# Where the last experts' weights are centred, and how the last stage of the program is ordered and filled

### Which function is being tuned?

```python
logits = xt @ w_g                                  # 2048 tokens, 8 experts
top_v, top_i = jax.lax.top_k(logits, 2)
probs = softmax of the two
exp_rank = running place of each choice within its expert; places over 640 are dropped
exp_batches = einsum('tec,td->ecd', sec_mask, xt)  # 8 experts x 640 rows
h = gelu(einsum('ecd,edf->ecf', exp_batches, c_fc))
exp_out = einsum('ecf,efd->ecd', h, c_proj)
out = cb_weight @ exp_out                          # each token: its two choices, weighed
return layernorm(x + out)
```

### What was edited?

1. The centring of `moe_out` leaves VectorE. GpSimd does it, by halving sums in a spare part of `lent`, before its scatter of the third group.
2. `rank` is split: `label` (the weights and numbers of the rows) runs apart from it, ahead of `count` at the end, and in the f attention the two stand in successive steps.
3. Rows are turned and copied one expert further ahead: those of expert e + 2 ahead of the second product of e.
4. The second product goes tile by tile through two banks: each tile of 128 rows is weighed on its own and sent when it is weighed; before, the five tiles were weighed in two parts, of 3 and 2.
5. In the last norms the mean of group g is taken after the sums of group g + 1.
6. `stay_awake` is called at six more places of the last stage: 4, 2, 6, 8, 64 and 24 matmuls.

```diff
+        means = lent[:, 2 * SEQ * ROW:2 * SEQ * ROW + 256].rearrange("p (f n) -> p f n", f=SLICES)
...
+            def centre_out():
+                pool.wait_ge(S("moe_in1"), 32)
+                for e in range(EXPERTS):
+                    w = moe_out[:, e, :, :]
+                    pool.tensor_tensor(means[:, :, 0:64], w[:, :, 0:64], w[:, :, 64:128], ALU.add).then_inc(S("halved"), 1)
+                    n = 64
+                    while n > 1:
+                        n //= 2
+                        pool.wait_ge(S("halved"), e * 8 + 7 - n.bit_length())
+                        ins = pool.tensor_tensor(means[:, :, 0:n], means[:, :, 0:n], means[:, :, n:2 * n], ALU.add)
+                        ins.then_inc(S("halved"), 1)
+                    pool.wait_ge(S("halved"), e * 8 + 7)
+                    pool.tensor_scalar(means[:, :, 0:1], means[:, :, 0:1], -1.0 / D, None, ALU.mult).then_inc(S("halved"), 1)
+                    pool.wait_ge(S("halved"), e * 8 + 8)
+                    pool.tensor_tensor(w, w, means[:, :, 0:1].broadcast_to([128, SLICES, D]),
+                                       ALU.add).then_inc(S("out_centred"), 1)
+                    pool.wait_ge(S("out_centred"), e + 1)
...
+                    if l and g + 1 == GROUPS:
+                        centre_out()
...
-                    pool.wait_ge(S("weighted"), GROUPS * EXPERTS + e * 2 + (1 if c < 3 else 2))
+                    pool.wait_ge(S("weighted"), GROUPS * EXPERTS + e * CHUNKS + c + 1)
...
+            stay_awake(4, 4)
             pe.wait_ge(S("res6"), GROUPS)
             pe.matmul(ps[:, CENTRE[6], :], W("center"), res6[:, :], start=True, stop=True).then_inc(S("centred"), 1)
+            stay_awake(4, 2)
             pe.wait_ge(S("squared"), LAST + 1)
             pe.matmul(ps[:, MEAN[6], :], W("mean"), sq[:, :], start=True, stop=True).then_inc(S("var"), 1)
+            stay_awake(4, 6)
             turn_rows(GROUPS - 1)
+            stay_awake(4, 8)
             count(GROUPS - 1)
+            stay_awake(4, 64)
...
             def down(e):
 
                 pe.wait_ge(S("gelu"), UPS + (e + 1) * SLICES)
-                if e:
-                    pe.wait_ge(S("weighted"), GROUPS * EXPERTS + 2 * e)
                 for c in range(CHUNKS):
+                    n = e * CHUNKS + c
+                    if n >= 2:
+                        pe.wait_ge(S("weighted"), GROUPS * EXPERTS + n - 1)
                     for f in range(SLICES):
-                        mm = pe.matmul(ps[:, 6 + c // 3, c % 3 * D:(c % 3 + 1) * D],
-                                       hidden[e % 2][f][:, c * L:(c + 1) * L], moe_out[:, e, f, :],
+                        mm = pe.matmul(ps[:, 6 + n % 2, 0:D], hidden[e % 2][f][:, c * L:(c + 1) * L], moe_out[:, e, f, :],
                                        start=(f == 0), stop=(f == SLICES - 1))
-                    if c == 2 or c == CHUNKS - 1:
-                        mm.then_inc(S("down"), 1)
+                    mm.then_inc(S("down"), 1)
 
             pe.wait_ge(S("moe_in1"), 32)
-            pe.wait_ge(S("weights_centred"), 2 + EXPERTS)
+            pe.wait_ge(S("out_centred"), EXPERTS)
             turn_places(0)
             up(0)
+            turn_places(1)
             for e in range(EXPERTS):
                 if e + 1 < EXPERTS:
-                    turn_places(e + 1)
                     up(e + 1)
+                if e + 2 < EXPERTS:
+                    turn_places(e + 2)
                 down(e)
 
             for g in range(GROUPS):
@@ -917,17 +947,20 @@
                 elif g == 2:
                     pe.wait_ge(S("gelu"), UPS + EXPERTS * SLICES)
                 pe.matmul(ps[:, g, :], W("center"), x5[:, (g + 1) * TOK:(g + 2) * TOK], start=True, stop=False)
-            for g in range(GROUPS):
-                pe.wait_ge(S(f"landed{g}"), 48)
-                for t in range(SEQ):
-                    for k in range(2):
-                        mm = pe.matmul(ps[:, g, t * L:(t + 1) * L], both[g][:, k, t, :], ident, start=False,
-                                       stop=(k == 1 and t == SEQ - 1))
-                mm.then_inc(S("centred"), 1)
-                pe.wait_ge(S("squared"), norms_before(7, g) + 1)
-                if g == 2:
-                    pe.wait_ge(S("weighted"), GROUPS * EXPERTS + 2 * EXPERTS)
-                pe.matmul(ps[:, 4 + g, :], W("mean"), sq_of[g % 2][:, :], start=True, stop=True).then_inc(S("var"), 1)
+            stay_awake(4, 24)
+            for g in range(GROUPS + 1):
+                if g < GROUPS:
+                    pe.wait_ge(S(f"landed{g}"), 48)
+                    for t in range(SEQ):
+                        for k in range(2):
+                            mm = pe.matmul(ps[:, g, t * L:(t + 1) * L], both[g][:, k, t, :], ident, start=False,
+                                           stop=(k == 1 and t == SEQ - 1))
+                    mm.then_inc(S("centred"), 1)
+                if g:
+                    pe.wait_ge(S("squared"), norms_before(7, g - 1) + 1)
+                    if g == 3:
+                        pe.wait_ge(S("weighted"), GROUPS * EXPERTS + CHUNKS * EXPERTS)
+                    pe.matmul(ps[:, 3 + g, :], W("mean"), sq_of[(g - 1) % 2][:, :], start=True, stop=True).then_inc(S("var"), 1)
...
+            def label(g, c):
+                dve.wait_ge(S("parts"), 2 * g + 2)
+                c.link(dve.tensor_scalar(apart[:, 0, :], apart[:, 1, :], 1.0, None, ALU.add))
+                c.link(dve.reciprocal(apart[:, 0, :], apart[:, 0, :]))
+                dve.wait_ge(S("scattered"), g * 2 * SEQ * 16)
+                dve.tensor_tensor(rows[:, 1, :, D + 1], apart[:, 0, :], apart[:, 1, :], ALU.mult)
+                dve.tensor_copy(rows[:, 0, :, D + 1], apart[:, 0, :])
+                for k in range(2):
+                    for t in range(SEQ):
+                        ins = dve.tensor_scalar(rows[:, k, t, D:D + 1], token[:, :],
+                                                float((k * GROUPS + g) * TOK + t * L), None, ALU.add)
+                c.link(ins)
...
-                both_ = apart[:, 1:3, :]
-                dve.wait_ge(S("parts"), 2 * g + 2)
-                c.link(dve.tensor_scalar(apart[:, 0, :], apart[:, 1, :], 1.0, None, ALU.add))
-                c.link(dve.reciprocal(apart[:, 0, :], apart[:, 0, :]))
-                c.mark(dve.tensor_tensor(rows[:, 1, :, D + 1], apart[:, 0, :], apart[:, 1, :], ALU.mult))
-                c.link(dve.tensor_copy(rows[:, 0, :, D + 1], apart[:, 0, :]))
-                c.link(dve.tensor_reduce(both_, ranks[:, :, :, :], AX.X, ALU.add))
-                c.link(dve.tensor_tensor(apart[:, 3, :], apart[:, 3, :], apart[:, 2, :], ALU.add))
-                c.mark(dve.tensor_tensor(apart[:, 4, :], apart[:, 4, :], apart[:, 1, :], ALU.add))
-                c.link(dve.tensor_tensor(apart[:, 5, :], apart[:, 5, :], apart[:, 2, :], ALU.subtract))
-                c.mark(dve.tensor_scalar(apart[:, 0, :], apart[:, 1, :], float(CAPACITY), FAR, ALU.is_gt, ALU.mult))
-                c.link(dve.tensor_scalar(apart[:, 3, :], apart[:, 3, :], float(CAPACITY), FAR, ALU.is_gt, ALU.mult))
-                c.mark(dve.tensor_tensor(apart[:, 4, :], apart[:, 4, :], apart[:, 0, :], ALU.add))
-                c.link(dve.tensor_tensor(apart[:, 5, :], apart[:, 5, :], apart[:, 3, :], ALU.add))
+                c.link(dve.tensor_reduce(numbers[:, :, :], ranks[:, :, :, :], AX.X, ALU.add))
+                c.mark(dve.tensor_scalar(apart[:, 0, :], numbers[:, 0, :], float(CAPACITY), FAR, ALU.is_gt, ALU.mult))
+                c.mark(dve.tensor_tensor(apart[:, 3, :], apart[:, 3, :], numbers[:, 1, :], ALU.add))
+                c.mark(dve.tensor_tensor(apart[:, 4, :], apart[:, 4, :], numbers[:, 0, :], ALU.add))
+                c.link(dve.tensor_tensor(apart[:, 5, :], apart[:, 5, :], numbers[:, 1, :], ALU.subtract))
+                c.mark(dve.tensor_scalar(apart[:, 3, :], apart[:, 3, :], float(CAPACITY), FAR, ALU.is_gt, ALU.mult))
                 dve.wait_ge(S("scattered"), g * 2 * SEQ * 16)
-                for k in range(2):
-                    for t in range(SEQ):
-                        dve.tensor_scalar(rows[:, k, t, D:D + 1], token[:, :],
-                                          float((k * GROUPS + g) * TOK + t * L), None, ALU.add)
-                dve.tensor_copy(place[:, :, :], apart[:, 4:6, :]).then_inc(S("placed"), 1)
+                c.link(dve.tensor_tensor(place[:, 0, :], apart[:, 4, :], apart[:, 0, :], ALU.add))
+                dve.tensor_tensor(place[:, 1, :], apart[:, 5, :], apart[:, 3, :], ALU.add).then_inc(S("placed"), 1)
...
-            def centre_out(e):
-                dve.wait_ge(S("weights_centred"), 2 + e)
-                w = moe_out[:, e, :, :]
-                mean = tmp[:, 0:SLICES]
-                weights.link(dve.tensor_reduce(mean, w, AX.X, ALU.add))
-                weights.link(dve.tensor_scalar(mean, mean, -1.0 / D, None, ALU.mult))
```

(55 more changed lines are left out.)

### What did one profiled run look like?

One profiled execution on the slowest core, in us unless ns is written; L12 is line 12 of the kernel. 1 busy time (PEld: TensorE's weight loads), 2 busy tenths in 40 slices (PEclk: granted clock), 3 DMA queues, 4 the chain that ended last, 5 costly groups with the idle time before them and its releaser, 6 DMA issues.

```text
span 1753.4 us, 20989 instructions
## 1 busy us (share of the span) xinstructions
PE 1416.1 (81%) x8424; PEld 673.2 (38%) x8456; DVE 930.0 (53%) x1462; ACT 774.7 (44%) x1305; POOL 445.4 (25%) x238
## 2 busy tenths in 40 slices
PE   3789878788799887798898887797798776786696
PEld 1234434234244443233344443243244342233574
DVE  4953434966843444956843346956723555943111
ACT  5544334644544435645444435545434335513122
POOL 0720000641800010723700011814500010810242
PEclk8999899999999899999999999999998899997798
DMA  9100000000000000000000000000002000000202
GB/s 266 39 0 0 1 1 1 1 4 4 3 0 1 1 9 5 0 4 7 1 0 1 2 13 0 1 5 1 0 1 97 1 13 1 0 1 2 79 26 87
DMA packets 23906, 29.86 MB, mean 17 GB/s; under 512 B 1926, under 2 KB 20877, under 8 KB 23072
## 3 DMA queue, kind: packets, MB, share of 16 engines
q1 hardware_dynamic: 21216, 20.16, 4.3%
q0 software_dynamic: 2592, 8.35, 1.3%
HBM read 18.54 MB, written 10.56 MB: 17 GB/s over the span
## 4 chain that ended last, share of the span: by engine, by line
PE 56%; DVE 20%; POOL 9%; ACT 8%; issue 5%; DMA 1%; another core or an unknown queue 0%; POOLq 0%; DVEq 0%; SPq 0%
POOL arena L391 7%; PE ps L614 6%; PE ps L597 6%; PE ps L705 6%; DVE arena L1378 6%; PE ps L500 5%; PE ps L728 4%; PE ps L683 4%; PE ps L709 3%; DVE mx L1494 3%; PE ps L887 2%; PE ps L898 2%; ACT arena L1159 2%; POOL lent L379 1%; DVE ps L1373 1%
## 5 line engine op out<-in xcount | busy, mean ns | idle before, releaser
L500 PE MATMUL ps<-arena,pw 128*128 128x512 f32 x512 | 249.0, 611 | 11.8 <-POOL arena L391 11.8
L1378 DVE TENSOR_TENSOR_SCAN arena<-dA,ps 128x1024 f32<-128x1024 f32 x96 | 219.5, 2287 | 3.9 <-POOL arena L391 0.7
L1159 ACT ACTIVATE arena<-ps 128x512 f32<-128x512 f32 (+1 forms) x256 | 136.5, 593 | 141.2 <-PE ps L709 71.5
L365 POOL DMA_INDIRECT slots<-lent,place x32 | 31.6, 986 | 587.9 <-DVE place L1482 579.3
L1494 DVE TENSOR_REDUCE mx<-ps 128x16 f32<-128x2048 f32 (+1 forms) x64 | 119.1, 1865 | 112.9 <-PE ps L683 112.7
L391 POOL TENSOR_TENSOR arena<-arena,sq 128x1024 f32<-128x1024 f32 x64 | 150.6, 2353 | 61.0 <-PE ps L500 38.0
L391 POOL TENSOR_TENSOR arena<-arena,rs 128x1024 f32<-128x1024 f32 x64 | 150.5, 2352 | 14.9 <-DVE arena L1378 14.9
L705 PE MATMUL ps<-shared 32*128 32x512 f32 (+1 forms) x512 | 132.9, 677 | 11.5 <-ACT top_rows L1143 8.2
L500 PEld LDWEIGHTS ps<-arena,pw 128*128 128x128 f32 x512 | 95.5, 193 | 116.1 <-issue 75.8
L1117 ACT ACTIVATE arena<-ps 128x512 f32<-128x512 f32 x128 | 76.3, 597 | 137.6 <-PE ps L614 137.5
L614 PE MATMUL ps<-even_result,moe_in 128*128 128x512 f32 x256 | 134.4, 610 | 0.0
(11 more groups left out here) (380 smaller groups left out, 2261.7 us busy)
## 6 DMA issues: line engine op xcount, KB each, us to landing
slots<-blank SPq DMA_DIRECT2D x1, 2600.0 KB, 34.4
pw<-params SPq DMA_DIRECT2D x1, 2169.0 KB, 12.9
choices<-blank SPq DMA_DIRECT2D x1, 2048.0 KB, 39.2
moe_in<-w_in POOLq DMA_DIRECT2D x1, 2048.0 KB, 16.5
moe_out<-w_out POOLq DMA_DIRECT2D x1, 2048.0 KB, 21.5
moe_in<-w_in SPq DMA_DIRECT2D x1, 2048.0 KB, 7.2
moe_out<-w_out SPq DMA_DIRECT2D x1, 2048.0 KB, 11.7
shared<-choices SPq DMA_DIRECT2D x8, 256.0 KB, 5.2
```

The source lines that it names most:

```text
L500: mm = pe.matmul(ps[:, 4 + h, :], ident, seed[:, h, :] if n < 0 else hc[:, n % 2, h, :], start=(n < 0), stop=(n == NS - 1))
L1159: act.activation(pt[0:keys, u, :], ps[0:keys, 4 + k % 3, :], ACT.Exp, scale=scale).then_inc(S("exp"), 1)
L1378: dve.tensor_tensor_scan(hs[:, n % 2, :, :].rearrange("p h t -> p (h t)"), decays.rearrange("p h t -> p (h t)"), drive.rearrange("p h t -> ...
```

### How fast was the old version?

| | |
|---|---|
| time, median of 3 runs | 1756.37 us (1753.9 to 1758.76) |
| time of the profiled execution | 1755.18 us |
| its span | 1753.4 us |
| busy over the span | PE 81%, DVE 53%, ACT 44%, POOL 25% |
| granted TensorE clock, 1350 to 1370 us, 1370 to 1390 us | 0.84, 0.76 |
| granted clock, 1600 to 1640 us, by tens | 0.51, 0.50, 0.50, 0.50 |
| granted clock, 1650 to 1720 us | 1.00 |
| granted clock, 1720 to 1730, 1730 to 1740, 1740 to 1754 us | 0.83, 0.66, 0.87 |

### What happened to the run time?

The kernel now needs 1.7% less time.

The changed kernel takes 1725.76 us (median of 4 runs, 1724.41 to 1728.71) against 1755.74 us for the kernel before in the same comparison (1753.9 to 1758.76): 30.0 us less, a ratio of 0.983, 95% interval 0.9811 to 0.9849. The profiled execution's span went from 1753.4 to 1724.1 us, 29.3 us less.

What follows compares the result with a forecast made beforehand. The prediction held that in two places, the fourth group's x attention and the last stage, the chain runs through work the change removes. Terms summed to 35 us, less 3, giving 1724 us, between 1712 and 1740.

Steps and rivals of the forecast that it cites:

- what had been taken off the sum: Whole kernel: 3 us off the 35 us sum, for fillers not holding the clock everywhere and tile-wise waits in the second product.
- the centring in the last x attention: Fourth group's x attention, 76.2 us against the third's 62.0: centring moved to idle GpSimd leaves the path whole, 14 us.
- the expert order: Last stage, between a second product and the next first product: seven gaps of 1.3 us give 0.8 each, 6 us.
- the earlier last sends: End of the last stage: the earlier last send gives 1.5 us.
- the 3 us for the first expert's first product: Last stage: fillers ahead of the first expert's first product, 7.5 instead of 4.6 us after idleness, give back 3 us.
- what else the fillers give: Norm and routing before the first expert, all at clock 0.5: fillers give back about 4 us.
- the last norms: End of the kernel: a higher clock and the reordered means give 2.5 us.
- the shorter chain of routing on VectorE: Routing: a shorter chain gives 2 us.
- the split of the routing in the f attention: f attention: splitting the routing gives perhaps 2 us over three groups.
- The other side: Half clock through 64 fillers, about 28 us, and GpSimd slowing VectorE as the centring did: about 1764 us; slower, chance 0.02.

### Why the time came out within the range

The forecast was 1724 us and the kernel took 1725.8: a gain of 32 us was forecast from 1756.4, and 30.0 were measured against 1755.7. The largest term was right in size and in its cause. Of the smaller ones, one missed altogether and two were too large, and what had been taken off the sum made up for most of it.

**The main cause, and right: the centring in the last x attention.** The prediction compared the x attention of the fourth group (76.2 us) with that of the third (62.0) and gave the whole difference, 14 us, to the centring of the last experts' weights on VectorE. With the centring moved to GpSimd and nothing else changed, the kernel took 1740.7 us against 1754.1, 13.4 less, and that stretch fell from 77.0 to 63.4 us. It is the largest part of the 30 us. The comparison of two groups carried a thing that VectorE's own durations would have missed: the centring itself stood ahead of VectorE's maxima of the scores for 4.9 us twice, and after each delay TensorE worked at half clock, 1.87 us for 32 matmuls instead of 1.01; the two chains of waits give 8.6 us to the centring and 5.4 to the clock. The step from "off VectorE" to "off the path whole" was nearly right: the maxima, which read PSUM, took 1.45 us beside GpSimd's work as well, but three short instructions of VectorE behind them, which read SBUF, took 1.16 instead of 0.61 us at one place, and some 0.8 us of the path went that way. The Trainium skill's GPSIMD Engine Reference, section Key points, says that GpSimd shares its SBUF interfaces with VectorE and contends with those of its instructions that have two SBUF inputs, among others. By that, the trace agrees for the last of the three: it subtracts one SBUF input from another and took 0.61 us beside an addition of GpSimd's, and 0.23 in the kernel before.

**Right in size: the expert order.** Six us were forecast for turning the rows one expert further ahead, and 1.5 for the earlier last sends. The period of an expert fell from 10.35 to 9.32 us, which is 6.2 us over the six periods. That the 6 us fit is in part luck: the prediction counted seven gaps at 0.8 us each, and there were six, as the one ahead of the second expert stayed (1.3 us in both kernels), at 1.03 us each, since a first product right behind a second one also took 4.31 instead of 4.57 us. And the last send came 2.1 us nearer to the second-last expert's second product. With that order taken back out of the changed kernel it took 1732.6 us, 6.9 more. The same order alone on the kernel before gave only about 3 us; its trace shows the 8 us gained and 5.5 of them lost again, 2.2 in the last norms, where TensorE's clock stayed at half for longer, and 3.3 in the x attention, whose code had not changed.

**Wrong: the 3 us for the first expert's first product.** The prediction said that 64 fillers (matmuls whose results nobody reads) fit into the wait for the rows ahead of the experts and give back the half clock behind it. They fit too well: they took 14.0 us, ended 4.9 us before the rows landed, and the product still took 7.32 us instead of 7.52. The 14 us had been worked out and the wait of 19.8 us had been read, so the 5 us left over stood in the numbers; what was not asked is whether the clock would survive them. With 88 fillers and no idle time the product took 4.57 us, and the stretch from the count, TensorE's last work in the routing, to the second expert's first product was 2.7 us shorter.

**Too large: what else the fillers give.** The prediction put 4 us on the norm and the routing before the scatter. From the last group's projection to the count it was 3.2 us less. But without any new filler that stretch took 1.9 us less too, in an execution in which the clock happened to be high in the norm. Over four executions with them and four without, the norm differs by 1.1 us between the means, and the stretch behind it by 1.3 us in every one; so some 2.4 us are theirs up to the count. Without all six calls the kernel took 1727.3 us, which can't be told from 1725.8; the fillers' whole share, 64 among them, is some 2 us.

**Too large: the last norms.** 2.5 us were put on a higher clock and the reordered means; 1.1 us came between the first sums and the end, and 0.2 were lost in front of them. The first sums took 2.05 instead of 3.78 us, but the first mean now stands behind the second group's sums and waited for their rows. With the old order of sums and means put back the kernel took 1725.2 us, which leaves open whether the new one pays.

**About right:** the shorter chain of routing on VectorE, with 2 us forecast, measured 1.6 from the count to the landed rows, and 1.5 in the kernel without the new fillers; the split of the routing in the f attention, with 2 us over three groups forecast, measured 0.65, 0.55 and 0.62 in the second, third and fourth.

**Luck in the total.** The terms added up to 35 us, and the prediction took off 3 for fillers that don't hold the clock everywhere and for waits between the tiles of the second product. The first half of that reason is what happened, though the term itself still stood in the sum; the second did not, as a second product took 4.47 us after and 4.46 before. That the 3 us are the size of the term that missed is luck.

**The other side.** As the strongest way to a slower kernel the prediction had the clock stay at half through the 64 fillers, 28 us in all, and GpSimd slow VectorE as much as the centring did, 1764 us together. The fillers took 14.0 us, and the slowing cost some 0.8. Nor does 1764 come out of the prediction's own terms: with the order of the experts, the earlier sends and the two parts of the routing kept (11.5 us) and 10 us of fillers beyond the landing added, it is 1755.

### What carries over to other kernels?

Where the same stage runs several times and one instance is longer, take the whole difference as the price of what only that instance does: it holds the neighbours' clock and waits as well, 13 us here for 10 us of centring on the path. Work moved to GpSimd can leave the path and still slow VectorE's short instructions beside it, here by some 0.8 us. Fillers in a wait had to last as long as the wait: 64 that ended 4.9 us early bought 0.2 us, 88 that reached the end bought 2.7. And a reordering that starts an operation behind another transfer needs that transfer's landing time, not only the period that it shortens.

### What did the runs show of the hardware?

- After idle time TensorE's first product of 16 matmuls took 7.52, 7.57 and 7.49 us (about 20 us idle), 6.46 (18.4 us idle), 7.32, 7.27 and 6.33 (4.8 to 5.0 us idle) and 4.57 (none). Idle time of 5 us cost about as much as 20.
- When the clock falls and rises differs between executions of unchanged code: 1.12 or 2.08 us for the same pair of matmuls, 77.0 or 80.3 us for the same x attention. Differences of 2 or 3 us between two single traces are of that size.
- Three short instructions of VectorE that read SBUF (128x16 elements each) took 0.61 us together alone and 1.15, 1.16, 1.19, 1.24, 1.30 and 1.44 us at the same place beside GpSimd's additions, in the six kernels that have them; the maxima from PSUM took 1.44 us either way.
- The 64 fillers ran at 218 ns each (13.98 / 64). The Trainium skill's TensorE: Matmul & The Clock Gate, section "Wait — 56ns, not 53.3ns?", gives 215.7 ns start to start for 512 columns at the higher level; this trace agrees within 2%.
- GpSimd's indirect sends are now what the end waits for: one every 1.27 us against 0.89 us for a tile of the second product. The last ten ran without a pause from 1686.57 us, and the last of them began 4.3 us after the last tile had been weighed (timeline of the kernel after):

```profile
1686.57 0.97 POOL L425 DMA_INDIRECT choices<-dA,goal  x1 [2.70 <-DVE dA L1843]
...
1693.42 0.35 DVE L1843 TENSOR_SCALAR dA<-ps,shared 128x128 f32<-128x128 f32 x1 [0.54 <-PE ps L928]
...
1698.05 0.97 POOL L425 DMA_INDIRECT choices<-dA,goal  x1 [0.30 <-issue]
```
